# Row sums inverted by ln and exp, one group's state sum by transposes, and a new order of units

## The edit

The second group's `sum_s` takes a state in six 128x128 transposes, which add up in PSUM as token rows, and one matmul with the identity for the last 13 tokens of each sample. A new unit `yt` turns the finished sum back: ScalarE copies it to SBUF, and TensorE transposes it into two banks from which `y` reads. For the row sums of both groups ScalarE computes exp(-ln(x)) from PSUM, and VectorE only multiplies. The order of units is new on all four engines.

```diff
+                elif kind == "sum_s" and g:
+                    j = S * g + k
+                    pe.wait_ge(s_hc.sem, j + 1)
+                    h = ring[:, j % NRING, :].rearrange("p (a l) -> p a l", l=LP)
+                    for b in range(GB):
+                        for m in range(MD):
+                            mm(P[:, bank + b, 128 * m:128 * m + 128], h[:, GB * m + b, 1:129], ident[:, :],
+                               start=(k == 0 and m == 0), stop=(k == S - 1), is_transpose=True, skip_group_check=True)
+                    l0, n = BLOCKS[-1]
+                    mm(P[:, bank, MD * 128:MD * 128 + MD * GB * n], ident[:, :], h[:, :, 1 + l0:1 + l0 + n], start=False,
+                       stop=(k == S - 1), skip_group_check=True).then_inc(s_add.sem, 1)
+                elif kind == "yt":                       # TensorE
+                    for b in range(GB):
+                        pe.wait_ge(s_yt.sem, b + 1)
+                        for m in range(MD):
+                            at_col = 256 * m + 128 * b
+                            last = nc.tensor.transpose(P[:, bank + at_col // 512, at_col % 512:at_col % 512 + 128],
+                                                       y_tok[:, b, 128 * m:128 * m + 128], ident[:, :])
+                        last.then_inc(s_yb.sem, 1)
...
+                elif kind == "yt":                       # ScalarE
+                    act.wait_ge(s_add.sem, s_add.at(g))
+                    A(y_tok[:, k, :], P[:, PLACES["sum_s", g, 0][0] + k, 0:MD * 128], ACT.Copy).then_inc(s_yt.sem, 1)
+                elif kind == "sum":
+                    act.wait_ge(s_sum.sem, s_sum.at(g, k + 1))
+                    if g or k:
+                        act.wait_ge(s_ctx.sem, s_ctx.at(g, k))
+                    v = inverse[:, :, :].rearrange("p a l -> p (a l)")
+                    chain.link(A(v, P[:, bank, 0:MC * L], ACT.Ln))
+                    A(v, v, ACT.Exp, scale=-1.0).then_inc(s_inv.sem, 1)
...
                 elif kind == "sum":                      # VectorE
-                    dve.wait_ge(s_sum.sem, s_sum.at(g, k + 1))
-                    link(T.reciprocal(inverse[:, :, :], P[:, bank, 0:MC * L].rearrange("p (a l) -> p a l", l=L)))
+                    dve.wait_ge(s_inv.sem, s_inv.at(g, k + 1))
...
-        "A.norm B.rec A.scale B.bx B.rec B.bx B.rec B.bx A.qp*3 B.rec B.bx B.rec B.bx A.S*2 B.rec A.S*2 B.bx A.S "
-        "B.rec A.S*3 A.pl B.y A.pl B.wout*3 B.norm A.w1 B.scale A.sum*2 B.gu*2 A.x3 B.gu*2 A.ow*3 B.dn*3 B.norm "
+        "B.rec B.bx A.norm B.rec A.scale B.bx B.rec B.bx B.rec B.bx A.qp B.rec A.qp B.bx A.qp B.rec B.bx B.rec "
+        "B.bx A.S*4 B.rec A.S*4 A.pl B.y A.pl B.wout*3 A.x3 B.norm B.scale A.sum*2 B.gu*4 A.ow B.dn A.ow*2 B.dn*2 "
...
-        "B.mt A.e1 B.mt A.w1 B.S2*4 B.ctx B.S2*4 A.e1*3 B.ctx A.w1 A.e1*3 B.tr A.e1*2 B.m1*6 A.e1*2 B.w2*2 A.e1*4 "
+        "B.mt*2 A.e1 A.w1 B.S2*4 B.ctx A.w1 B.S2*4 B.sum B.ctx A.e1*2 B.sum A.e1*3 B.tr B.m1*6 A.e1*4 B.w2 A.e1*3 "
```

More of the change, by code:

```diff
@@ L103, in in_order @@
     return units
-BANKS = {"conv": 1, "tr": 2, "z": 2, "xp": 1, "b0": 1, "dt": 1, "sum_s": 2, "wout": 1, "gu": 2, "dn": 1, "qp": 1, "qk": 1, "v": 1,
+BANKS = {"conv": 1, "tr": 2, "z": 2, "xp": 1, "b0": 1, "dt": 1, "sum_s": 2, "yt": 2, "wout": 1, "gu": 2, "dn": 1, "qp": 1, "qk": 1, "v": 1,
          "S": 2, "mt": 1, "pl": 2, "S2": 2, "ctx": 1, "sum": 1, "ow": 1, "m1": 1, "m2": 1, "gate": 1, "cbt": 1, "b2": 1,
@@ L124, in next @@
             return BXB - 1, []
+        if kind == "yt":
+            return BXB, [self.tenant[BXB]]
         ring = kind in ("sum_s", "gate", "cbt", "b2", "e1", "eo") or (kind == "tr" and k == 4)
@@ L135, in take @@
         if kind == "b0" or (kind == "sum_s" and k):
+            return bank, before
+        if kind == "yt":
+            self.tenant[bank:bank + 2] = [("y", g, 0)] * 2
             return bank, before
@@ L155 @@
     PE_: in_order(
[L156 to L159, removed]
[5 rows of a table removed]
-    ACT_: in_order(
-        "A.tr A.z*3 B.tr A.xp A.dt*2 A.dtend A.dec*3 B.z*2 B.acc A.dec B.z A.dec*2 B.acc A.dec*4 B.acc B.xp A.dec "
[5 rows of a table removed]
@@ L172 @@
-    DVE_: in_order(
[L173 to L176, removed]
-        "A.norm B.rec A.scale B.bx B.rec B.bx B.rec B.bx A.qp*3 B.rec B.bx B.rec B.bx A.S*2 B.rec A.S*2 B.bx A.S "
-        "B.rec A.S*3 A.pl B.y A.pl B.wout*3 B.norm A.w1 B.scale A.sum*2 B.gu*2 A.x3 B.gu*2 A.ow*3 B.dn*3 B.norm "
-        "B.scale A.m2 B.qp*3 A.m2*2 A.norm A.scale B.S A.w1 A.xs A.gate B.S*4 A.top B.S*2 A.cbt B.S B.pl A.b2 "
[3 rows of a table removed]
+        "A.conv B.conv A.tr A.z*3 B.tr A.xp A.dt*3 A.b0 B.z A.sum_s*2 B.z*2 A.sum_s*3 B.xp B.dt*3 A.sum_s*11 "
@@ new lines @@
+        "A.wout*3 B.sum_s*2 A.tr B.sum_s A.gu*4 B.sum_s*2 A.dn*3 B.sum_s*4 A.tr A.qp*3 A.v*2 B.sum_s*2 A.qk*12 "
+        "A.S B.sum_s A.S*3 B.sum_s*2 A.v A.mt A.S*2 B.sum_s A.S*2 B.sum_s A.pl A.v A.mt A.S2*2 B.yt A.S2 A.pl "
+        "B.wout*2 A.S2 B.wout A.ctx A.S2*4 A.sum A.ctx B.tr A.sum B.gu*4 A.ow*2 B.dn A.ow B.dn A.tr B.dn A.m1*6 "
+        "B.tr A.m2 B.qp*2 A.m2 B.qp A.m2 B.qk*8 B.v B.qk*4 A.tr B.S B.v*3 A.gate B.S*2 A.e1*3 B.S*2 A.e1*3 B.S "
+        "A.e1*2 B.S*2 A.e1*4 B.mt*2 A.cbt B.pl A.eo B.S2*2 A.eo B.S2*2 A.b2*2 B.pl B.ctx A.b2 B.S2*2 A.eo B.S2*2 "
@@ new lines @@
+        "A.e1 B.sum A.e1 B.ctx A.eo B.sum A.eo A.e1*3 B.ow*3 B.tr A.eo B.m1*6 A.e1*2 B.m2*3 A.e1*5 A.eo B.tr A.eo "
+        "B.gate A.eo*3 B.e1*3 A.eo B.cbt B.e1*2 B.b2*3 B.e1*7 B.eo*3 B.e1*5 B.eo*3 B.e1*7 B.eo*6"),
+    ACT_: in_order(
+        "A.tr A.z*3 B.tr A.xp A.dt*2 A.dtend A.dec*5 B.z*3 A.dec*5 B.acc B.xp A.dec*2 B.acc*2 B.dt*2 A.dec*2 B.dt "
+        "B.dtend A.dec*2 B.dec*3 A.setup B.dec A.wout*3 B.dec*2 A.scale1 A.tr B.dec*2 A.gu*4 B.dec*2 A.dn*3 B.dec "
+        "A.tr B.dec*3 A.qp*3 B.dec A.v*2 B.dec A.qk*12 A.mt A.v B.yt*2 A.v A.mt A.S2*4 A.ctx A.S2*4 A.sum A.ctx "
[3 rows of a table added]
@@ new lines @@
+    DVE_: in_order(
+        "A.conv A.norm A.scale B.conv B.norm A.z*2 B.scale A.z A.x1 B.x1 A.dt A.neg A.dt A.dtend A.bx A.rec A.bx "
+        "A.rec A.bx A.rec A.bx A.rec B.z A.bx A.rec B.z A.bx B.z A.rec A.bx A.rec A.bx A.rec A.bx A.rec A.bx "
+        "A.rec A.bx A.rec A.bx A.rec A.bx A.rec B.dtend A.bx A.rec A.bx A.rec A.bx A.rec B.bx B.rec B.bx A.y "
+        "B.rec B.bx B.rec A.norm B.bx B.rec B.bx B.rec B.bx B.rec A.gu B.bx A.gu B.rec B.bx A.gu*2 B.rec B.bx "
+        "B.rec B.bx A.norm B.rec A.scale B.bx B.rec B.bx B.rec B.bx A.qp B.rec A.qp B.bx A.qp B.rec B.bx B.rec "
+        "B.bx A.S*4 B.rec A.S*4 A.pl B.y A.pl B.wout*3 A.x3 B.norm B.scale A.sum*2 B.gu*4 A.ow B.dn A.ow*2 B.dn*2 "
+        "B.norm B.scale A.m2 B.qp*2 A.w1*2 B.qp A.m2*2 A.norm A.scale B.S A.xs B.S*2 A.gate B.S*5 A.top B.x3 "
+        "A.cbt B.pl A.b2*2 A.eo*2 B.pl A.w1 A.b2 B.sum A.eo*2 B.sum A.w1 B.ow A.eo B.ow*2 A.eo B.m2*3 B.norm "
+        "B.scale A.eo*2 B.gate B.xs B.top A.eo*3 B.cbt A.eo B.b2*3 B.w2 B.gl*7 B.w1 B.w2 B.eo*2 B.gl*2 B.eo "
+        "B.gl*5 B.w1 B.gl B.eo*2 B.w2 B.eo B.gl*8 B.eo B.gl B.w2 B.eo*5"),
@@ L183 @@
     POOL_: in_order(
-        "A.norm B.norm A.acc A.hc*16 B.hc*2 A.norm B.hc*2 A.h0w B.hc*5 A.norm B.hc*7 B.h0w B.norm A.x5 B.norm "
+        "A.norm B.norm A.acc A.hc*16 B.hc*2 A.norm B.hc*3 A.h0w B.hc*4 A.norm B.hc*7 B.norm B.h0w A.x5 B.norm "
         "A.norm A.h1x B.x5 B.h1x B.norm")}
@@ L190 @@
           "gelu_and_others": {"gelu", "tanh"}}
-USES = {"z": {"tanh"}, "dtend": {"exp", "ln"}, "dec": {"exp"}, "gu": {"silu"}, "S2": {"exp"}, "m1": {"gelu"}, "gate": {"exp"},
+USES = {"z": {"tanh"}, "dtend": {"exp", "ln"}, "dec": {"exp"}, "gu": {"silu"}, "S2": {"exp"}, "sum": {"exp", "ln"}, "m1": {"gelu"}, "gate": {"exp"},
         "e1": {"gelu"}}
@@ L337, in early_fusion_program @@
         bc = [bc_ew[:, k, :] for k in range(NBC // 2)] + [bc_own[:, k, :] for k in range(NBC // 2)]
+        y_tok = cut(dt[1][:, :, :].rearrange("p m n -> p (m n)"), 0, GB, MD * 128)
         early = pT[:, :, :].rearrange("p a l -> p (a l)")
@@ L388, in early_fusion_program @@
         s_add, e_y = signal("y_added", S), signal("y_evac", len(BLOCKS))
+        s_yt, s_yb = signal("y_token_rows_out", 0), signal("y_turned_back", 0)
         s_wo, e_wo, s_x1 = signal("wout_done", NT), signal("wout_evac", NT), signal("x1_again", 1)
@@ L401, in early_fusion_program @@
         s_cx, e_cx = signal("ctx_done", GB), signal("ctx_evac", GB)
+        s_inv = signal("row_sums_inverted", GB)
         s_sum, s_ctx = signal("row_sums_spread", GB), signal("ctx_divided", GB)
@@ L1245, in _ @@
                     dve.wait_ge(s_add.sem, s_add.at(g))
-                    for t, (l0, n) in enumerate(BLOCKS):
+                    bank = PLACES["sum_s", g, 0][0]
+                    for t, (l0, n) in enumerate(BLOCKS if g else []):
+                        if t == NT - 1:
+                            y = P[:, bank, MD * 128:MD * 128 + MD * GB * n].rearrange("p (m b l) -> p m b l", m=MD, b=GB)
+                        else:
```

(6 more changed lines are left out.)

## The program it belongs to

```python
A_bar = jnp.exp(dt[..., None] * A)                       # 384 channels x 16 states
Bx = (dt * z)[..., None] * Bm[:, :, None, :]
_, h = jax.lax.associative_scan(comb, (A_bar, Bx), axis=1)
y = jnp.einsum('blds,bls->bld', h, Cm) + D_skip * z      # sum over the 16 states
x = residual + y @ W_out.T
...
scores = jnp.einsum('bqhd,bkhd->bhqk', q, k) / jnp.sqrt(jnp.float32(D))
attn = jax.nn.softmax(scores, axis=-1)                   # exp(...) / row sum
ctx = jnp.einsum('bhqk,bkhd->bqhd', attn, v).reshape(B, N, E)
x = x + ctx @ out_w.T + out_b
```

## Where the time went without the edit

| | |
|---|---|
| median of three runs | 342.13 us |
| the profiled execution | 342.28 us, its span 340.5 us |
| spans of the 8 cores | 335.7 to 340.5 us, mean granted TensorE clock 0.925 to 0.959 |
| TensorE (PE) busy | 297.8 us (87%) |
| weight loads (PEld) busy | 223.0 us (66%) |
| VectorE (DVE) busy | 221.0 us (65%) |
| ScalarE (ACT) busy | 175.0 us (51%) |
| GpSimd (POOL) busy | 85.4 us (25%) |
| chain that ended last | PE 68%, DVE 21%, issue 3%, ACT 3% |

### One profiled run, no edit

The page is one execution under the profiler, slowest core; times in us unless marked ns, Lnnn a source line. Parts: engine busy times, 40 slices in busy tenths (PEclk is TensorE's granted clock), DMA queues, the critical chain, the costliest instruction groups (busy, mean ns, idle before and its releaser), DMA issues.

```text
span 340.5 us, 4897 instructions; the slowest of 8 cores (335.7 to 340.5 us)
## 1 busy us (share of the span) xinstructions
PE 297.8 (87%) x1772; PEld 223.0 (66%) x1772; DVE 221.0 (65%) x394; ACT 175.0 (51%) x356; POOL 85.4 (25%) x71
## 2 busy tenths in 40 slices
PE   2897686745589999899899999999999999999996
PEld 2775432312246756555757787697888788979996
DVE  2527999999897999797556233676448004646851
ACT  1118747954356857603541262858462454567470
POOL 0152256545657456422300210200001002000000
PEclk9979789999997999789858999698999999999999
DMA  7931679852322342400000000002031200023131
GB/s 178 285 107 27 222 211 162 259 102 78 91 68 72 69 127 105 163 0 2 0 2 0 0 3 0 2 0 94 2 102 61 69 3 0 3 92 101 63 97 25
DMA packets 11587, 25.93 MB, mean 76 GB/s; under 512 B 1896, under 2 KB 4116, under 8 KB 11564
## 3 DMA queue, kind: packets, MB, share of 16 engines
q1 hardware_dynamic: 11352, 25.51, 26.6%
q10 hardware_dynamic: 212, 0.12, 0.1%
HBM read 25.12 MB, written 0.51 MB: 75 GB/s over the span
## 4 chain that ended last, share of the span: by engine, by line
PE 68%; DVE 21%; issue 3%; ACT 3%; DMA 2%; POOL 2%; SPq 0%; DVEq 0%; ACTq 0%; POOLq 0%
PE P L572 17%; DVE ring L1241 10%; PE P L647 8%; PE P L580 6%; PE P L581 6%; DVE P L1233 5%; PE P L793 2%; PE P L741 2%; PE P L816 2%; PE P L817 2%; PE P L818 2%; DMA pT<-in_patches 2%; PE P L794 2%; PE P L796 2%; PE P L795 2%
## 5 line engine op out<-in xcount | busy, mean ns | idle before, releaser
L647 PE MATMUL P<-ring,ident 128*128 128x462 f32 (+1 forms) x128 | 56.4, 573 | 18.0 <-POOL ring L1380 17.9
L1241 DVE TENSOR_TENSOR_SCAN ring<-abar,P 128x852 f32<-128x852 f32 x32 | 61.7, 1927 | 2.4 <-PE P L647 1.6
L826 ACT ACTIVATE abar<-dt,negA 128x282 f32<-128x282 f32 x96 | 42.8, 520 | 17.0 <-DVE ring L1241 15.2
L647 PEld LDWEIGHTS P<-ring,ident 128*128 128x128 f32 x128 | 24.0, 201 | 41.9 <-POOL ring L1380 27.5
L1380 POOL TENSOR_TENSOR ring<-ring,bc_early 128x846 f32<-128x846 f32 x16 | 29.2, 1828 | 33.5 <-DVE P L1233 33.5
L826 ACT ACTIVATE ge<-P,vec 128x282 f32<-128x282 f32 x48 | 23.9, 506 | 25.5 <-PE P L797 18.1
L1380 POOL TENSOR_TENSOR ring<-ring,bc 128x846 f32<-128x846 f32 x16 | 29.2, 1828 | 28.1 <-DVE P L1233 27.2
L572 PE MATMUL P<-ew,ge 128*128 128x192 f32 (+1 forms) x144 | 26.7, 340 | 0.0
L572 PEld LDWEIGHTS P<-ew,ge 128*128 128x128 f32 (+1 forms) x144 | 21.6, 170 | 3.1 <-issue 0.3
L1342 DVE SCALAR_TENSOR_TENSOR h0n<-P,comb,h0n 128x192 f32<-128x192 f32 (+1 forms) x24 | 9.7, 409 | 19.3 <-PE P L818 10.3
L1353 POOL TENSOR_TENSOR sm<-sm,half 128x6 f32<-128x6 f32 (+1 forms) x8 | 11.0, 1369 | 38.4 <-DVE sm L1043 22.4
(11 more groups left out here) (202 smaller groups left out, 669.9 us busy)
## 6 DMA issues: line engine op xcount, KB each, us to landing
ew<-in_ew SPq DMA_DIRECT2D x6, 768.0 KB, 5.1
bc_early<-state_rows SPq DMA_DIRECT2D x16, 282.0 KB, 5.3
bc<-state_rows SPq DMA_DIRECT2D x16, 282.0 KB, 5.5
ew<-in_ew SPq DMA_DIRECT2D x6, 576.0 KB, 4.1
w_mw<-in_mw SPq DMA_DIRECT2D x1, 768.0 KB
pT<-in_cw SPq DMA_DIRECT2D x2, 288.0 KB, 4.3
w_mw<-in_mw SPq DMA_DIRECT2D x1, 576.0 KB
w_wgf<-in_wgf SPq DMA_DIRECT2D x1, 512.0 KB, 6.7
```

The source lines that it names most:

```text
L647: last = mm(P[:, bank + i, 0:MD * GB * (cols.stop - cols.start)], ident[:, :], h[:, :, cols], start=(k == 0), stop=(k == S - 1))
L826: return nc.scalar.activation(out_, in_, func, **kw)
L1241: T.tensor_tensor_scan(ring[:, j % NRING, :], abar[:, j % NABAR, :], bx_in_psum(), 0.0, ALU.mult, ALU.add).then_inc(s_h.sem, 1)
```

## On the chip

Faster: a run takes 0.87% less time than it did.

The changed kernel takes 340.28 us (median of 9 runs, 336.71 to 353.49) where the kernel before, beside it, takes 341.83 (9 runs); the ratio is 0.9913, 95% interval [0.9887, 0.9939], about 3.0 us less. On another chip it took 338.14 (6 runs) against 341.78 (17 runs), ratio 0.9887 [0.9864, 0.9910], 3.9 us less.

The account below looks back on a forecast made before the run. TensorE and VectorE were taken as nearly full from 108 to 158 us, TensorE as full behind 190. Sum: 342.1 - 4 + 1 - 2 = 337.1, about 1 us more from A's score reductions: 336 us, 330.5 to 341.5 in 8 of 10 cases.

Parts of the forecast that it names:

- The sum of a state would take 0.8 to 1.0 us of TensorE instead of 1.51: B's state sums, 108 to 158 us: six transposes and a small matmul save 8 to 11 us of TensorE over 16 states.
- VectorE would be full soon, so that 4 of those us count: 108 to 158 us: VectorE, with about 4.4 us left, fills; most saved TensorE time becomes waiting for scans; 4 us gained.
- Turning the sum back would cost 1 us: Before B's `y`: two ScalarE copies of about 0.5 us each, six transposes of 0.7 us, partly under A's scores; 1 us lost.
- A's score reductions, put behind B's last products, would give 1 us: A's score reductions, moved from between B's last products to behind them: about 1 us gained.
- Ln and exp would give 1.5 us for each row sum and 2 us in all: Row sums: about 1.3 us replaces 2.81; A's two, between `ctx` and B's feed-forward, save 3 us, about 1 hidden.
- TensorE's other work hide a third: Between A's `ctx` and B's feed-forward: TensorE's other work hides about 1 of the 3 us from A's two row sums.
- B's two row sums give nothing: B's two row sums lie under A's experts, where TensorE is full, so shortening them gains nothing.
- The two more table loads: Under A's experts, at B's row sums: ScalarE has two more table loads, off the path.
- Behind 190 us what was won would reach the end: Behind 190 us: TensorE is full and its work is the same, so earlier gains reach the end.
- The strongest way to the other side, a lower clock for 20 us and 344 us in all: TensorE, less filled, gets a lower clock, as 0.81 at 140 to 158 us; about 8 us lost; 344 us; slower 0.10.

## Review

### Why the forecast of 336 us, from 330.5 to 341.5, held, and which of its terms did not

The measured time, 340.28 us against 341.83 (and 338.14 against 341.78 on a second chip), lies in the range and on the side that was forecast, but the gain is 3.0 to 3.9 us where 6 were expected, and the number came out of terms that erred both ways. **The main cause of the gain that the runs show is the row sums inverted by ln and exp on ScalarE: added to the kernel with the new order and the old sum, they brought a typical core (the median span of cores at their usual clock) from 339.1 to 335.4 us, 3.7 us.** The order alone had cost it 1.3 us (337.8 to 339.1), and the shorter sum of the states, added last, gained 0.9 to 1.7 us (to 334.5 or 333.7). With the old sum the kernel took 338.61 us in its one comparable execution, no more than the changed kernel on its two chips (340.28 and 338.14).

The place of the gain agrees. Counted from A's first scan, the changed kernel is 0.9 to 1.3 us behind the kernel before at the end of `y` of B. It gains 3.1 us from there to A's first expert matmul, where A's row sums stand (64.0 to 60.9 us), and 2.2 us behind it.

How the whole divides between ln and exp and the shorter sum is not shown, because the two overlap. With the shorter sum kept and only the reciprocal put back on VectorE, ten cores had a median of 335.3 us. By that, ln and exp are worth 0.8 to 1.6 us on top of the shorter sum, and the shorter sum 3.8 us without them (339.1 to 335.3), so either would have most of the gain without the other. The figure is a weak one: those are ten cores out of four executions that took 346.49 to 355.38 us as wholes.

**The sum of a state would take 0.8 to 1.0 us of TensorE instead of 1.51: held.** It took 0.84 us, 10.7 us less over 16 states.

**VectorE would be full soon, so that 4 of those us count: right in mechanism, and right at the last scan alone.** The last scan ended 3.0 to 3.3 us earlier, counted from the first scan of A. From B's first to its last scan VectorE was idle for 6.1 us before and for 3.9 after. About 0.9 us of the rest is VectorE work that the new order took out of that stretch: one of A's score reductions, 1.0 us long, now comes behind the last scan. With every transpose done twice, so that TensorE lost its saving again and nothing else changed, VectorE was idle for 7.1 us there, the last scan came 2.8 us later, and the kernel took 341.14 us: 3.4 us more, by the ratios, for 10.6 us of TensorE time. Where the rest went can be counted up to `y` of B, from the doubled transposes to the single ones: 10.6 us less work, 1.2 us more idle (27.2 to 28.4), 6.9 us more lost to a lower clock (10.2 to 17.1), which leaves 2.5, and `y` came 2.6 us earlier.

**Turning the sum back would cost 1 us: this term was mis-sized.** On one core the stretch from the end of the last scan to the end of `y` was 5.9 us, and 10.1 us after the change. With the old sum in the new order it was 8.0, so turning back costs 2.1 us; the transposes back stand behind A's scores in TensorE's order and started 1.7 us after the copies were there.

**A's score reductions, put behind B's last products, would give 1 us: this step failed.** Four of A's eight stand between the last scan and `y` now, where three did, and VectorE waits 1.9 us for A's scores ahead of them. Of the 4.2 us that the stretch from the last scan to `y` grew by, 2.1 are this new order's, as the old sum in the new order shows (8.0 us instead of 5.9). What the earlier scans won, `y` lost: it came 0.9 to 1.3 us later than before, and the order alone made a typical core 1.3 us slower.

**Ln and exp would give 1.5 us for each row sum and 2 us in all: right for each row sum; the sum was too small where the old sum of the states was kept, and perhaps too large where it was not.** It took 1.14 us in place of 2.81, so 1.7 for each, 3.3 for A's two. The forecast let TensorE's other work hide a third. In the new order with the old sum nothing hid: from `y` of B to A's first expert matmul the order alone took 64.5 us and with ln and exp 60.7, and TensorE's idle time there fell from 6.0 to 3.0 us. On top of the shorter sum the ten cores give 0.8 to 1.6 us. The kernel before took 64.0 us there, so in its own order the term may be smaller; that was not tried. That B's two row sums give nothing was not tried by itself either. The two more table loads that the forecast gave ScalarE there came (10 behind 160 us on core 5, where there were 8), and the new order saved two ahead of it: 15 in all, as before.

**Behind 190 us what was won would reach the end: it did, and more, by luck.** From A's first expert matmul to the end a core took 115.7 us before and 113.5 after. All 8 cores of before had 3.4 us or more at half clock (1.2 GHz) in that part, 1.7 us lost or more, and none of the changed kernel had. With the order alone 4 of 8 were free of it, with ln and exp all. The forecast had no term for it, and by the typical core it is about half of the measured gain.

**The strongest way to the other side, a lower clock for 20 us and 344 us in all: the clock fell, the time did not rise.** The forecast counted about 8 us lost "at that level"; at a granted clock of 0.81, 20 us lose 3.8 us. Over 108 to 158 us on core 5 the granted clock went from 1.00, 0.99 and 0.82 to 0.97, 0.87 and 0.75, while TensorE's idle time rose from 2.3 to 6.7 us. Up to `y` the clock lost 17.1 us instead of 8.5, and still the kernel was faster. That it cost little because it fell where TensorE had become the engine that waits is a reading of these figures; no run kept the clock and left the rest.

The Trainium skill, "TensorE: Matmul & The Clock Gate", section "Part 1: The HAM clock gate (the "warmup" mystery)", says that the gate goes by how busy the engine has been recently. The trace agrees where only the amount of transposes differs: 45.1 of the 50 us busy at 1.00, 1.00 and 0.91 with every transpose doubled (core 7), 43.3 us at 0.97, 0.87 and 0.75 without (core 5). Across the orders the busy sum alone does not decide: the kernel before had 47.7 us busy and 0.82 in the last stretch. Section "Part 4: PE-mode transpose" of the same page says that a transpose "doesn't count as PE-busy the same way". Here the measurement decides against it: with twice the transposes the clock was 1.00, 1.00 and 0.91, and with ordinary matmuls of the same length in their place 1.00, 1.00 and 0.91.

Open is how much a kept clock would have won in this stage. VectorE's 3.9 us of idle time from B's first to its last scan are the most that the scans could end earlier there; a kernel that keeps TensorE busy with work it needs there was not tried. Open too, as said, is the size of ln and exp with the transposes in place.

### What to carry to other kernels

Where two engines are nearly full, the idle time of the second is the most that relieving the first can win, and it was so here: 7.1 us idle between the scans with the longer sum, 3.9 with the shorter one, and a last scan 2.8 us earlier for 10.6 us less work. Then look at the step that follows the stage: what is moved out of the full stretch must not land between its last unit and the next link of the chain. Two operations of 2.8 us each, one behind the other, that other engines wait for, were worth 3.7 us of a typical core when they were shortened alone; 10.6 us spread over an engine that then waits were worth 2.3 to 3.4. When two such savings overlap, take each out of the finished kernel before the gain is put down to one.

### What the runs showed of the hardware that was not expected

Float32 transposes add up in PSUM as matmuls do, start 0.11 us apart at full clock even with a new 128x128 weight load each (six in 0.66 us), and take half the time of the same product in ordinary mode: a state took 0.84 us with them and 1.52 us with plain matmuls in their place (1.34 and 0.18).

TensorE's clock took back more of a saving than waiting did: of 10.6 us taken off, 6.9 us came back as a lower clock and 1.2 us as idle time up to `y` of B, though the busy time alone makes the engine look hardly relieved (297.8 to 294.5 us).

The same kernel meets the half-clock stretches at different places on different cores. In the changed kernel's first profile core 4 had one more at 18 us and longer ones at 59 and 103 us, lost 20.5 us of clock up to `y` where five others lost 17.1, and took 338.7 us where they took 333.2 to 335.5; that one core was the time of the kernel.
